# Token shift by halves with gates and values by turns, and the second attention's weights loaded a stage earlier

## The diff under test

In the low-rank stage the sync queue's last three loads are now the weights of the second attention, into a small arena that is given back when the token shift begins. In the second attention both turned weights are copied by ScalarE, which then runs one small exponent; its queue starts with the first context. The token shift has ScalarE copy the turned banks and run a small sigmoid first; the mix, the keys and the squares go by halves of 448 columns, and TensorE does gates and values by turns, with gates two batches ahead.

```diff
-def single_attention(nc, st, phase, io, wq, wk, wv, gate=1):
+def single_attention(nc, st, phase, io, gate=1):
...
         xs, qs = (m.sb(n, [P, DC, R]) for n in ("xs", "qs"))
-        wqs, wks, wvs, wqT, wkT = (m.sb(n, [P, DC, D]) for n in ("wq", "wk", "wv", "wqT", "wkT"))
+        wqs, wks, wvs = st["ready"]
+        wqT, wkT = (m.sb(n, [P, DC, D]) for n in ("wqT", "wkT"))
         raw = [m.sb(f"raw{b}", [P, DC, S2]) for b in range(B)]
...
         mean = [m.sb(f"mean{u}", [P, DC, T]) for u in range(2)]
-        negmax, total, inv, gain = (m.sb(n, [T, B]) for n in ("negmax", "total", "inv", "gain"))
+        negmax, total, inv, gain, warm = (m.sb(n, [T, B]) for n in ("negmax", "total", "inv", "gain", "warm"))
         psS, psT, psU, psV = ([banks[:, 2 * n + u, :] for u in range(2)] for n in range(4))
-        wq_loaded, wk_loaded, wv_loaded = (m.sem(n) for n in ("wq_loaded", "wk_loaded", "wv_loaded"))
+        wq_loaded, wk_loaded, wv_loaded = st["ready_loaded"]
         raw_loaded, rows_loaded = ([m.sem(f"{n}{b}") for b in range(B)] for n in ("raw_loaded", "rows_loaded"))
...
-            for t, z, sem in ((wqs, wq, wq_loaded), (wks, wk, wk_loaded)):
-                sp.dma_start(t, z.rearrange("(c p) n -> p c n", p=P)).then_inc(sem, 16)
             load_raw(0)
             load_rows(0)
-            sp.dma_start(wvs, wv.rearrange("(c p) n -> p c n", p=P)).then_inc(wv_loaded, 16)
             for b in range(1, B):
...
             norm.vector_statistics(dve)
-            dve.wait_ge(w_turned, 2)
-            dve.tensor_copy(wkT.rearrange("p c n -> p (c n)"), banks[:, 5, :]).then_inc(wk_moved, 1)
             norm.vector_rows(dve)
...
             act.copy(wqT.rearrange("p c n -> p (c n)"), banks[:, 4, :]).then_inc(wq_moved, 1)
+            act.wait_ge(w_turned, 2)
+            act.copy(wkT.rearrange("p c n -> p (c n)"), banks[:, 5, :]).then_inc(wk_moved, 1)
+            act.activation(warm, st["half"][:], ACT.Exp)
             queries(0)
...
             sp.dma_start(b2[:], broadcast_rows(io["L0_ffn_b2"], T)).then_inc(loaded, 16)
+            for t, z, sem in zip(st["ready"], (io["L1_xattn_Wq"], io["L1_xattn_Wkv"][:, 0:D], io["L1_xattn_Wkv"][:, D:2 * D]),
+                                 st["ready_loaded"]):
+                sp.dma_start(t, z.rearrange("(c p) n -> p c n", p=P)).then_inc(sem, 16)
...
         y = m.sb("y", [T, 2, D])
+        warm = m.sb("warm", [T, B])
         psA = [m.ps(f"psA{j}") for j in range(4)]
         psR = [m.ps(f"psR{j}") for j in range(4)]
-        loaded, rest_made = m.sem("loaded"), m.sem("rest_made")
-        scaled, mix_done = m.sem("scaled"), m.sem("mix_done")
+        first_loaded, rest_loaded = m.sem("first_loaded"), m.sem("rest_loaded")
+        rest_made, scaled, mix_done = m.sem("rest_made"), m.sem("scaled"), m.sem("mix_done")
         k_ready, relu_done, k_done = m.sem("k_ready"), m.sem("relu_done"), m.sem("k_done")
...
             for n, z in enumerate(("L1_ffn_mu_r", "L1_ffn_mu_k")):
-                sp.dma_start(mu[:, n, :], columns(io[z]), allow_slow_non_contiguous=True).then_inc(loaded, 16)
-            for t, z in ((wk, "L1_ffn_W_kT"), (wr, "L1_ffn_W_rT"), (wv, "L1_ffn_W_vT")):
-                sp.dma_start(t[:], io[z].rearrange("(c p) n -> p c n", p=P)).then_inc(loaded, 16)
+                sp.dma_start(mu[:, n, :], columns(io[z]), allow_slow_non_contiguous=True).then_inc(first_loaded, 16)
+            for t, z, sem in ((wk, "L1_ffn_W_kT", first_loaded), (wr, "L1_ffn_W_rT", rest_loaded),
+                              (wv, "L1_ffn_W_vT", rest_loaded)):
+                sp.dma_start(t[:], io[z].rearrange("(c p) n -> p c n", p=P)).then_inc(sem, 16)
...
         def _(dve):
-            norm.vector_statistics(dve)
-            norm.vector_output(dve)
-
-            norm.wait(dve)
-            dve.wait_ge(loaded, 80)
-            dve.tensor_scalar(rest[:], mu[:], -1.0, 1.0, ALU.mult, ALU.add).then_inc(rest_made, 1)
-            for n, j in enumerate((1, 0)):
+            def mix(n):
+                j, f = 1 - n // 2, n % 2
+                part = slice(f * HALF, (f + 1) * HALF)
                 for c in range(DC):
-                    dve.tensor_scalar(mixed[j][:, c, :], xT[:, c, :], mu[:, j, c:c + 1], None,
+                    dve.tensor_scalar(mixed[j][:, c, part], xT[:, c, part], mu[:, j, c:c + 1], None,
                                       ALU.mult).then_inc(scaled, 1)
-                dve.wait_ge(rest_made, 1)
-
-                dve.wait_ge(scaled, 2 * n + 2)
+                if n == 0:
+                    dve.wait_ge(rest_made, 1)
                 for c in range(DC):
-                    new = mixed[j][:, c, :].rearrange("p (b t) -> p b t", t=T)[:, :, 1:T]
-                    old = xT[:, c, :].rearrange("p (b t) -> p b t", t=T)[:, :, 0:T - 1]
+                    dve.wait_ge(scaled, DC * n + c + 1)
+                    new = mixed[j][:, c, part].rearrange("p (b t) -> p b t", t=T)[:, :, 1:T]
+                    old = xT[:, c, part].rearrange("p (b t) -> p b t", t=T)[:, :, 0:T - 1]
                     dve.scalar_tensor_tensor(new, old, rest[:, j, c:c + 1], new, ALU.mult,
                                              ALU.add).then_inc(mix_done, 1)
-            for n in range(4):
-                c, f = n // 2, n % 2
+            def square(n):
+                f, c = n // 2, n % 2
                 dve.wait_ge(relu_done, n + 1)
...
                                   ALU.mult).then_inc(k_done, 1)
+            norm.vector_statistics(dve)
+            norm.vector_rows(dve)
+            dve.wait_ge(first_loaded, 48)
+            dve.tensor_scalar(rest[:], mu[:], -1.0, 1.0, ALU.mult, ALU.add).then_inc(rest_made, 1)
+            dve.wait_ge(norm.evacuated, DC)
+            mix(0)
+            norm.wait(dve)
+            mix(1)
+            mix(2)
+            square(0)
+            square(1)
+            mix(3)
+            square(2)
+            square(3)
             for b in range(B):
...
         def _(pe):
-            norm.tensor(pe)
-            pe.wait_ge(mix_done, DC)
-            for n in range(4):
-                c, f = n // 2, n % 2
-                for k in range(DC):
-                    mm = pe.matmul(psA[n][:, 0:HALF], wk[:, k, c * P:(c + 1) * P],
-                                   mixed[1][:, k, f * HALF:(f + 1) * HALF], start=(k == 0), stop=(k == DC - 1))
-                mm.then_inc(k_ready, 1)
-            pe.wait_ge(mix_done, 2 * DC)
-            for b in range(B):
-
+            def gates(b):
+                pe.wait_ge(mix_done, 2 * DC + DC * (b // 4) + DC)
                 after(pe, r_done, b - 3)
...
-            pe.wait_ge(k_done, 4)
-            for b in range(B):
+            def values(b):
+                pe.wait_ge(k_done, DC * (b // 4) + DC)
+                if b < 4:
+                    pe.wait_ge(relu_done, b + 1)
                 after(pe, y_made, b - 3)
...
+            norm.tensor(pe)
+            pe.wait_ge(first_loaded, 48)
+            for n in range(4):
+                f, c = n // 2, n % 2
+                pe.wait_ge(mix_done, DC * (f + 1))
+                for k in range(DC):
+                    mm = pe.matmul(psA[n][:, 0:HALF], wk[:, k, c * P:(c + 1) * P],
+                                   mixed[1][:, k, f * HALF:(f + 1) * HALF], start=(k == 0), stop=(k == DC - 1))
+                mm.then_inc(k_ready, 1)
+            pe.wait_ge(rest_loaded, 32)
+            gates(0)
+            gates(1)
+            for b in range(B):
+                values(b)
+                if b + 2 < B:
+                    gates(b + 2)
         @block.scalar
         def _(act):
+            act.activation(warm, st["half"][:], ACT.Sigmoid)
+            for n in range(2 * DC):
+                k, c = n // 2, n % 2
+                act.wait_ge(norm.turned, n + 1)
+                act.copy(xT[:, c, 4 * k * T:4 * (k + 1) * T].rearrange("p (b t) -> p b t", b=4), norm.banks[n]
+                         ).then_inc(norm.evacuated, 1)
             for n in range(4):
...
         xT = sb("xT", [P, DC, R])
+        early = ctx.enter_context(ExitStack())
         for n in layers:
             recycle_semaphores(nc, st)
+            if n == 1:
+                m = Memory(nc, early, st, "ready", words=3 * DC * D, side="right")
+                st["ready"] = [m.sb(z, [P, DC, D]) for z in ("wq", "wk", "wv")]
+                st["ready_loaded"] = [m.sem(f"{z}_loaded") for z in ("wq", "wk", "wv")]
+            if n == 3:
+                early.close()
             if n == 0:
...
```

More of the change, by code:

```diff
@@ L2735, in flamingo_program @@
             elif n == 2:
-                single_attention(nc, st, "a1", io, io["L1_xattn_Wq"], io["L1_xattn_Wkv"][:, 0:D],
-                                 io["L1_xattn_Wkv"][:, D:2 * D], gate=1)
+                single_attention(nc, st, "a1", io, gate=1)
             elif n == 4:
```

## The computation

```python
# layer 1: low-rank feed-forward of rank 64, GELU between
# layer 2: one head over the context (8 x 375 x 256)
q = h @ Wq;  k = ctx @ Wkv[:, :256];  v = ctx @ Wkv[:, 256:]
x = x + tanh(g_xattn[1]) * softmax(q @ k.T / 16) @ v
# layer 3: the token shift
x_prev = concatenate([zeros, h[:, :-1]])
xr = mu_r * h + (1 - mu_r) * x_prev
xk = mu_k * h + (1 - mu_k) * x_prev
r = sigmoid(xr @ W_r.T)
out = r * (square(relu(xk @ W_k.T)) @ W_v.T)
x = x + tanh(g_ffn[1]) * out
```

## Where the time went without the edit

| | |
|---|---|
| time, median of 3 runs | 1308.14 us (1308.1 to 1309.41) |
| profiled execution, its own time | 1311.16 us |
| its span | 1309.4 us |
| busy in the span: TensorE, VectorE, ScalarE, GpSimd | 1157.5, 817.3, 660.4, 513.0 us |
| low-rank stage, 444 to 477 us: TensorE busy, granted clock | 21.95 us, 0.90 |
| second attention opens, 477 to 492 us: the same | 9.62 us of 15, 0.66 |
| its batches, 500 to 532 us: the same | 29.16 us of 32, 0.99 |
| token shift opens, 532 to 545 us: the same | 5.86 us of 13, 0.50 |
| its products, 545 to 558 us: the same | 13.00 us of 13, 0.99 |

### One profiled run, no edit

How to read it: one execution, slowest core, us unless ns; L and a number is a source line. 1 busy time by engine, 2 the same in 40 slices (tenths; PEclk the granted TensorE clock), 3 DMA queues, 4 the chain that set the end, 5 groups by cost and what they waited for, 6 DMA issues and landing times. The chain is left out here.

```text
span 1309.4 us, 23700 instructions
## 1 busy us (share of the span) xinstructions
PE 1157.5 (88%) x8549; PEld 880.4 (67%) x8549; DVE 817.3 (62%) x1967; ACT 660.4 (50%) x1536; POOL 513.0 (39%) x527
## 2 busy tenths in 40 slices
PE   3999999999999769658999965999999489999877
PEld 3677777777777436545777754888888367777544
DVE  6665555645544443575778756766665377777686
ACT  3345554445554313225667633665664057766565
POOL 1455554555555200028888772000101341361132
PEclk9999999999999879787999976999999779999997
DMA  6000000000000124030010044999993160000000
GB/s 192 2 12 13 8 6 13 1 13 1 1 1 1 34 76 138 24 96 23 24 46 25 12 133 158 376 377 379 350 343 125 51 191 24 14 14 2 2 8 22
DMA packets 81459, 109.03 MB, mean 83 GB/s; under 512 B 9664, under 2 KB 57168, under 8 KB 81344
## 3 DMA queue, kind: packets, MB, share of 16 engines
q1 hardware_dynamic: 79568, 102.93, 24.4%
q0 software_dynamic: 1776, 4.59, 1.2%
HBM read 102.91 MB, written 4.59 MB: 82 GB/s over the span
## 5 line engine op out<-in xcount | busy, mean ns | idle before, releaser
L907 POOL TENSOR_SCALAR a_arena<-a_arena 112x487 f32<-112x487 f32 x128 | 192.7, 1517 | 176.9 <-DVE a_arena L1124 176.9
L1213 ACT ACTIVATE a_arena<-banks,a_arena 112x487 f32<-112x487 f32 x128 | 84.2, 663 | 192.0 <-DVE a_arena L1118 192.0
L1118 DVE TENSOR_REDUCE a_arena<-banks 112x2 f32<-112x974 f32 x64 | 75.0, 1172 | 101.5 <-PE banks L995 101.5
L397 POOL TENSOR_TENSOR a_arena<-a_arena 112x375 f32<-112x375 f32 x128 | 114.5, 920 | 24.4 <-ACT a_arena L704 24.1
L513 PE MATMUL banks<-ident,a_arena 112*126 112x112 f32 x768 | 106.2, 275 | 12.9 <-POOL a_arena L397 10.7
L513 PEld LDWEIGHTS banks<-ident,a_arena 112*126 112x126 f32 x768 | 77.9, 144 | 47.2 <-issue 27.1
L2060 DVE TENSOR_TENSOR f_up_low<-f_arena,f_up_high 128x1024 fp32r<-128x1024 f32 x80 | 95.7, 1218 | 9.5 <-ACT f_up_high L2232 9.5
L712 ACT COPY a_arena<-banks 126x336 f32<-126x336 f32 x128 | 56.0, 437 | 72.7 <-PE banks L513 72.7
L2232 ACT CAST f_up_high<-f_arena 128x1024 fp32r<-128x1024 f32 x84 | 84.2, 1055 | 8.3 <-DMA f_arena<-in_L_ffn_w1T 7.8
L93 PE MATMUL banks<-a_wv_high,a_kvT_high 128*122 128x512 f32 (+1 forms) x224 | 86.3, 385 | 2.1 <-DVE a_kT_low L1070 2.1
L2116 POOL DMA_INDIRECT f_arena<-f_rows,f_arena x21 | 20.2, 961 | 171.0 <-PE banks L2154 156.7
(11 more groups left out here) (342 smaller groups left out, 2901.2 us busy)
## 6 DMA issues: line engine op xcount, KB each, us to landing
f_arena<-in_L_ffn_w1T SPq DMA_DIRECT2D x42, 512.0 KB, 8.9
f_arena<-in_L_ffn_w3T SPq DMA_DIRECT2D x42, 512.0 KB, 9.2
f_arena<-in_L_ffn_w2T SPq DMA_DIRECT2D x21, 1024.0 KB
a_arena<-in_ctxT SPq DMA_DIRECT2D x24, 375.0 KB, 5.8
a_arena<-in_ctx SPq DMA_DIRECT2D x16, 375.0 KB
f_y<-f_arena SPq DMA_DIRECT2D x19, 128.0 KB, 8.0
a_arena<-in_L_xattn_Wkv SPq DMA_DIRECT2D x2, 1024.0 KB, 9.9
a_arena<-in_fside_BxSxS SPq DMA_DIRECT2D x8, 164.1 KB, 2.4
```

Source lines behind the costliest of these rows:

```text
L397: op = pool.tensor_tensor(z, z, gp[u], ALU.mult)
L907: pool.tensor_scalar(z, z, inv[:, n % 4, s:s + 1], None, ALU.mult).then_inc(p_ready, 1)
L1118: dve.tensor_reduce(negmax[:, n % 4, :], banks[0:T, 0:2, 0:KEYS], AX, ALU.max, negate=True).then_inc(max_ready, 1)
L1213: act.activation(prob[n % PR][s][:, 0:KEYS], banks[0:T, s, 0:KEYS], ACT.Exp, bias=negmax[:, n % 4, s:s + 1], accum_out=total[:, n % 4, s:s ...
```

## Timing with the edit

The edit saved 0.84% of the run time.

The kernel after takes 1297.10 us (median of 6 runs, 1294.48 to 1302.92) against 1308.78 us beside it (1308.1 to 1309.41): 11.7 us less by the medians. The ratio, which is estimated over the runs and is not that of the two medians, is 0.9916, 95% interval 0.9899 to 0.9933, so 0.84% or 11.0 us faster. The profiled execution took 1297.6 us, with a span of 1295.9 us.

The account below looks back on a forecast made before the run. TensorE's work was taken to stay the token shift's limit. The second attention's 4.4 us and the token shift's 5.6 us summed to 10.0 us less, so 1298.1 us, range 1294 to 1303 us.

Parts of the forecast that it names:

- Weights there when the attention opens: Second attention: with query weights already loaded and both copies on ScalarE, the product of the weights begins 3.2 us earlier.
- The exponent's table loaded in an idle time: Second attention: the 1.28 us table load ahead of the first exponent goes, since it is done while ScalarE is idle.
- Keys earlier by half a mix and two copies: Token shift: the key product waits for two copies less (1.4 us) and half a mix less (1.9 us), 3.3 us earlier.
- Only one row of VectorE's work left behind the last values: Token shift's end: only the last row's work, some 1.7 us, follows the last value product, before 4.0 us; 2.3 us gained.
- TensorE's work is the same: Token shift: TensorE's work (7.7, about 7 and 7.07 us) is unchanged and stays the limit.
- Loads of the context might catch up: Second attention: context loads, about every 4.9 us against 3.8 us a batch, may catch up and give back 2 us.
- gates and values wait on each other: Token shift, in the no-gain case with held attention: alternating products wait about 6 us; kernel 1309 us, within 0.2% given 0.04.

## Afterwards

### Why the prediction was right

The forecast was 10.0 us less, 1298.1 us; the time came out at 1297.1 us, 11.7 us less by the medians and 11.0 us by the ratio. The main cause is two shorter stages: the second attention, whose weights are there and whose exponent table is loaded when they are needed, and the token shift, whose keys start earlier and whose last rows are no longer waited for so long. Over all profiles the second attention takes 55.2 us on average with the old code (four profiles, 54.64 to 55.45) and 50.2 us with the new (five, 49.66 to 50.60), 4.9 us less. The token shift takes 37.9 us (three, 37.28 to 38.37, without the one that had extra fills) and 33.0 us (four, 32.23 to 33.89, without the one that had the old order of gates and values), 4.8 us less. Each part alone gave 5.5 us (attention) and 3.7 us (token shift) in timed runs, both together 10.3 us in a second comparison of the unchanged kernels, with an interval of 0.48 to 1.10% (7.9 us by the medians). The size is thus known to some 2 to 4 us, and that the forecast came within 1 us of the time is in part luck: the attention was forecast to gain 4.4 us and gave 4.9, the token shift 5.6 and gave 4.8, and the two misses cancel. No run took the attention's part or the mix apart any further; the shares below are read from traces.

- **Weights there when the attention opens, 3.2 us forecast.** The product of the two turned weight matrices starts 2.70 us after the stage's first statistic in place of 6.30 us: 3.6 us. Both the earlier load and ScalarE's copies are in this number. The three loads cost nothing that shows where they went: at the same clock the low-rank stage took 36.10 to 36.14 us without them and 36.13 to 36.26 us with them, in one profile 36.92.
- **The exponent's table loaded in an idle time, 1.28 us forecast.** The load of 1.28 us went to a place where ScalarE waits for TensorE, and the first exponent follows the copy ahead of it after 0.43 us in place of 1.84: 1.4 us. With the 3.6 us that makes 5.0 us, and 5.0 us is what the stage lost between the two profiles in which its row turns ran at full speed (54.64 us with the old code, 49.66 us with the attention's part alone). The Trainium skill, "ScalarE: Activation LUTs", section "What ACT_TABLE_LOAD costs", puts a switch at about 2.66 us with its drain. The load itself agrees with the trace, but in this place the whole switch cost 1.4 us, and the measurement decides.
- **Keys earlier by half a mix and two copies, 3.3 us forecast.** They start 6.68 us after the first statistic in place of 9.84: 3.16 us. The two terms missed a little in opposite directions: the mix starts 1.66 us earlier in place of 1.4, and takes 1.50 us less in place of 1.9.
- **Only one row of VectorE's work left behind the last values, 2.3 us forecast.** This distance fell from 4.05 to 2.2 us, 1.85 us. With only TensorE's order put back it was 4.05 us again and the stage 1.85 us longer. The size was a little high, since a part of the row before the last is also still to do when the last product ends: TensorE's last two values follow each other directly.
- **TensorE's work is the same: the amount is, its time in one execution is not.** The forecast took 7.7 us for the key products. They took 7.69, 8.36 and 8.78 us with the old token shift (9.24 us behind the extra fills) and 9.31, 8.57, 7.64 and 8.24 us with the new one (9.31 us with the old order of gates and values). Without them the token shift is 29.59 us in each of those three old profiles and 24.58 to 24.59 us in each of the four new ones, so the edit is worth 5.0 us. All the rest of the spread is the moment at which the granted clock goes from 0.5 to 1.0: it did so 2.8 to 6.2 us after the first key product, and in all nine profiles the products took 6.2 us and half of that time.

  In the first pair of profiles, one before and one after, the clock rose at about 545.3 us in both, so 6.1 us of the new key products and 2.9 us of the old ones ran at half speed, and 1.6 us of the earlier start was missing there. The other profiles do not show this as a price of the change: the rise came 4.5 us after the first key product on average with the old token shift (four profiles, 2.9 to 6.0) and 4.8 us with the new one (five, 2.8 to 6.2), so the clock rose earlier along with the keys, to within 0.2 us. The products themselves took 8.28 us on average in the three old profiles and 8.44 us in the four new ones. So few profiles cannot tell a loss of 0.2 us from none.

  The attention is alike. Its row turns took 2.93 us in the first profile after and 1.70 us in the first before, but they took 2.8 to 3.0 us in three of four profiles with the old code and in three of five with the new one. At the fast level the stage took 54.64 us with the old code and 49.66 and 49.74 us with the new; at the slow one 55.27 to 55.45 us and 50.54 to 50.60 us. Like against like the change gains 4.8 to 4.9 us; the first pair, old and fast against new and slow, shows 4.1.

  The Trainium skill, "TensorE: Matmul & The Clock Gate", section "What's actually happening", says that the monitor behind the clock runs freely and does not restart with the kernel; the traces agree in that the clock rose between 9.5 and 14.9 us after the token shift's first statistic in eight profiles, with one unchanged kernel giving 9.5 us and 12.8 us in its two.
- **Loads of the context might catch up, up to 2 us.** They did not: the exponents of the last batches stay 3.78 us apart, and in the stage after the change no engine waited for a load. Nor did gates and values wait on each other.

What nearly led astray was the first pair of profiles. It puts 11.3 us of the difference into the untouched sparse stage, whose last products ended late in that one execution of the kernel before (274.3 us, against 263.0 to 263.4 us in eight other profiles, one of the kernel before itself), and it hides part of this again, since the same execution was 2.5 us quicker than the usual one in the low-rank stage and had the shortest key products of the old code. The cause of the late products was not found. Had the timed runs of before held them, taking them away would have shown as 11 us; the kernel before had the same 1308 us without them.

One thing stays open. The third attention took 200.6 to 202.3 us behind the old token shift (four profiles, 201.3 on average) and 200.5 to 205.1 us behind the new one (five, 203.1). Most of this is one event: in two of the new ones (205.07 and 204.98 us) the granted clock was at 0.5 for 6.8 us, from about 185.4 us after the stage's first statistic, though TensorE had been busy for 4.8 and 4.7 of the 5 us before. An old profile that had run alike up to there kept its clock at 1.0 and took 202.31 us, 2.7 us less. The remaining 0.7 us may be chance, and whether the fall of the clock has to do with the change is not shown; no run was made for it.

### What to carry to other kernels

When a product's first operand arrives after its stage opens, load it a stage earlier; and where an engine with more work per row follows one with less, let the faster one alternate its two kinds of product, so that the slower one's work ends with it. Measure a stage's gain from stage start to stage start in several profiles and check it against timed runs: one profile can hold 11 us in a place that the change never touched. The clock is a reason for this too: one pair showed 1.6 us of a 3.2 us earlier start lost to the low clock, and the average of seven profiles showed 0.2 us (8.28 against 8.44 us for the same products). So compare the same products' time, and the moment of the clock's rise, before a loss is put down to the change.

### What the runs showed of the hardware

- The same products in the same stage took from 7.64 to 9.31 us, with one kernel giving both ends in its two profiles. In all nine profiles they took 6.2 us and half of the time from their start to the rise of the clock, 2.8 to 6.2 us.
- In two of nine executions the granted clock fell to 0.5 for 6.8 us within the third attention, after 5 us in which TensorE was busy for 4.7 and 4.8; an execution with the same work before that place kept 1.0.
- In one of nine executions what waited for TensorE's products started late for some 15 us, up to 5.2 us behind their recorded ends, with the granted clock at 1.0 for the first 6 us of it. From the first of 8 turns to the copy behind the 16 last products it took 15.9 us (1013.41 to 1029.28), where a second execution of the same kernel took 5.5 us (1018.38 to 1023.90). Why is open.
- A switch of ScalarE's table cost 1.4 us on the path, not more than its load of 1.28 us and a small rest.
